# A transformer block with experts: buffers held twice, instruction orders of front and end changed, the last tile's logits as a product of their own

**Trace summary.** One profiled execution on the slowest core, in us unless ns is written; L12 is line 12 of the kernel. 1 busy time (PEld: TensorE's weight loads), 2 busy tenths in 40 slices (PEclk: granted clock), 3 DMA queues, 4 the chain that ended last, 5 costly groups with the idle time before them and its releaser, 6 DMA issues.

```text
span 272.0 us, 8439 instructions
## 1 busy us (share of the span) xinstructions
PE 254.3 (93%) x2994; PEld 193.6 (71%) x2994; DVE 220.2 (81%) x484; ACT 143.4 (53%) x393; POOL 162.9 (60%) x250
## 2 busy tenths in 40 slices
PE   8789889999999999999999999999999999897863
PEld 7569566777677777878777777777778768675642
DVE  3588999998898898989889898989888988877341
ACT  2335556556565656555665755655656564624320
POOL 3066999849385466677692758667875574617000
PEclk9999999999999999999999999999999999999999
DMA  7995000000000000000000000000000000000000
GB/s 210 334 342 180 0 4 4 2 0 22 1 22 4 22 0 23 4 19 2 10 16 0 22 2 19 5 23 2 19 2 23 0 4 22 0 22 1 22 20 19
DMA packets 7528, 9.85 MB, mean 36 GB/s; under 512 B 944, under 2 KB 6208, under 8 KB 7360
## 3 DMA queue, kind: packets, MB, share of 16 engines
q1 hardware_dynamic: 7200, 8.94, 10.2%
q10 hardware_dynamic: 288, 0.39, 0.4%
HBM read 7.22 MB, written 2.11 MB: 34 GB/s over the span
## 4 chain that ended last, share of the span: by engine, by line
PE 81%; DVE 8%; DMA 4%; issue 3%; ACT 1%; SPq 1%; POOL 0%; DVEq 0%; ACTq 0%; POOLq 0%
PE ps L268 39%; PE ps L263 21%; PE ps L336 9%; PE ps L358 5%; PE ps L357 5%; DMA wmod_s<-wmod 4%; DVE ps L954 2%; DVE negm L960 2%; PE ps L408 2%; DVE shifted L966 1%; DVE xn L1006 0%; PE ps L275 0%; ACT hmT L724 0%; POOL rs L1390 0%; DVE hm L1043 0%
## 5 line engine op out<-in xcount | busy, mean ns | idle before, releaser
L1435 POOL TENSOR_SCALAR_AFFINE_SELECT own_p<-expT 128x512 f32<-128x512 f32 x64 | 41.9, 664 | 18.9 <-ACT expT L690 18.8
L1429 POOL TENSOR_SCALAR_AFFINE_SELECT prev_p<-expT 128x512 f32<-128x512 f32 x48 | 32.0, 677 | 33.1 <-ACT expT L690 33.1
L690 ACT ACTIVATE expT<-ps 128x512 f32<-128x512 f32 x64 | 36.7, 596 | 24.8 <-PE ps L263 24.0
L268 PE MATMUL ps<-wqkv_s,hT 128*128 128x512 f32 (+1 forms) x128 | 46.9, 490 | 0.5 <-ACT expT L690 0.3
L966 DVE TENSOR_TENSOR shifted<-ps,negm 128x512 f32<-128x512 f32 x64 | 42.8, 684 | 0.8
L263 PE MATMUL ps<-ident,shifted 128*128 128x128 f32 x256 | 39.3, 277 | 3.5 <-DVE shifted L966 1.9
L960 DVE TENSOR_REDUCE negm<-ps 128x8 f32<-128x1024 f32 x32 | 39.2, 1224 | 2.8
L263 PEld LDWEIGHTS ps<-ident,shifted 128*128 128x128 f32 x256 | 29.1, 141 | 12.4 <-issue 5.6
L268 PE MATMUL ps<-up_s,h2T 128*128 128x264 f32 (+1 forms) x128 | 35.5, 401 | 1.1 <-ACT h2T L632 1.1
L1390 POOL TENSOR_TENSOR rs<-ve,pow_s 128x1 f32<-128x1 f32 x32 | 17.8, 556 | 31.1 <-DVE ve L1001 19.5
L954 DVE COPY_PREDICATED ps<-take_prev,ps 128x1024 f32<-128x1024 uint8 x24 | 29.4, 1223 | 5.0 <-PE ps L336 4.9
(11 more groups left out here) (88 smaller groups left out, 441.3 us busy)
## 6 DMA issues: line engine op xcount, KB each, us to landing
out<-obuf SPq DMA_DIRECT2D x16, 128.0 KB, 1.7
xs<-x SPq DMA_DIRECT2D x3, 512.0 KB, 9.2
wmod_s<-wmod SPq DMA_DIRECT2D x1, 1024.0 KB, 10.2
gates<-gate_rows SPq DMA_DIRECT2D x1, 1024.0 KB, 5.0
wqkv_s<-wqkv SPq DMA_DIRECT2D x1, 512.0 KB, 4.9
up_s<-up_t SPq DMA_DIRECT2D x1, 512.0 KB, 9.5
down_s<-down SPq DMA_DIRECT2D x1, 512.0 KB, 10.5
xs<-x SPq DMA_DIRECT2D x1, 384.0 KB, 8.2
```

What stands on the lines that cost most here:

```text
L268: last = pe.matmul(dst, lhs_t(k), rhs(k), start=(k == 0), stop=(k == parts - 1))
L690: act.activation(expT[:, c, :, :].rearrange("p h q -> p (h q)"), ps[:, B_T[c], :], ACT.Exp).then_inc(a_exp[c], 1)
L1429: pool.affine_select(out=prev_p[:, c, :, :], in_=expT[:, c, :, :], compare_op=ALU.is_ge, fill=0.0, base=-1, pattern=[[0, CH], [-1, P]], ch ...
L1435: pool.affine_select(out=own_p[:, c, :, :], in_=expT[:, c, :, :], compare_op=ALU.is_ge, fill=0.0, base=0, pattern=[[0, CH], [1, P]], chann ...
```

**Starting point.**

| what | value |
|---|---|
| three runs | 273.14, 275.05, 275.36 us; median 275.05 us |
| profiled execution, its own time | 273.92 us |
| its span | 272.0 us |
| TensorE (PE) busy | 254.3 us, 93% |
| VectorE (DVE) busy | 220.2 us, 81% |
| GpSimd (POOL) busy | 162.9 us, 60% |
| ScalarE (ACT) busy | 143.4 us, 53% |
| chain that ended last, by engine | PE 81%, DVE 8%, DMA 4%, issue 3% |

**Computes.**

```python
mod = (silu(c) @ wmod)                      # six vectors of 256 for each batch: sa, ca, ga, sb, cb, gb
ga, gb = sign(g) * max(abs(g), 0.25)
h = layernorm(x) * (1 + ca) + sa
q, k, v = split(h @ Wqkv)                   # 256 x 768
q, k = rope(rmsnorm(q, qw)), rope(rmsnorm(k, kw))   # norm over 256, 16 heads of 16
p = softmax(q @ k.T / 4, mask: 0 <= i - j <= 127)
x = x + ga * ((p @ v) @ Wo)
h = layernorm(x) * (1 + cb) + sb
logits = h @ Wg.T                           # 8 experts
e, prob = argmax and its softmax value
y = (h @ A[e].T) @ Bw[e].T * 4 * prob       # rank 64
x = x + gb * y
```

**Patch.**

1. Nearly all tiles in SBUF between two engines get a second buffer, chosen by `t % 2` (x1 and obuf: four, `t % 4`), and the waits that protect them look back two steps instead of one.
2. The front's orders on all engines and those of tiles 12 to 15 are written anew; the loop over tiles 4 to 11 stays on TensorE. Tile 0's crossed products of the rotation move from GpSimd to VectorE. The rotation tables 2 and 3 are made later, the masks at the very beginning.
3. The matrix of the expert rows and that of the logits come from DRAM as one, in the order 256 expert rows, 8 logits, 8 unused columns of zeros, 256 expert rows.
4. For the last tile the logits are a product of their own, ahead of the expert rows; the rows are masked, transposed and evicted in two halves, and the down product starts with the first.

```diff
@@ buffers and waits, one of many @@
-        shifted = sb("shifted", [P, NC, CH, P])
+        shifted = sb("shifted", [P, 2, NC, CH, P])
...
             def subtract(t, c):
                 n, cc = c // 2, c % 2
-                done(dve, p_sT[c], t - 1)
+                done(dve, p_sT[c], t - 2)
...
@@ loads @@
-            sp.dma_start(up_s[:, :, 0:EXPERTS], gate_t.rearrange("(k p) n -> p k n", p=P)).then_inc(ld_w, 16)
-            sp.dma_start(up_s[:, :, EXPERTS:], up_t.rearrange("(k p) n -> p k n", p=P)).then_inc(ld_w, 16)
+            sp.dma_start(up_s[:, :, :], up_t.rearrange("(k p) n -> p k n", p=P)).then_inc(ld_w, 16)
@@ TensorE, helpers @@
+            def gate_last():
+
+                done(pe, a_h2T, LAST)
+                done(pe, v_sub[NC - 2], LAST)
+                done(pe, v_sub[NC - 1], LAST)
+                project(ps[:, GATE_BANK, 0:EXPERTS], lambda k: h2T[:, LAST % 2, k, :], lambda k: up_s[:, k, HALF_ER:HALF_ER + EXPERTS],
+                        DC, p_gate)
...
+            def hidden_T(t, *after, half=None):
+
+                done(pe, v_hm, t + (half or 0))
+                bank_free(pe, after)
+                flat = hm[:, t % 2, :, :].rearrange("p e r -> p (e r)")
+                part = range(EC) if half is None else range(EC // 2 * half, EC // 2 * (half + 1))
+                bank = 0 if half else B_HM
+                transposes(ps[:, bank, part[0] * P:], [flat[:, k * P:(k + 1) * P] for k in part], p_hm)
 
             def project_down(t, *after):
                 pe.wait_ge(g_fold, folds(t))
                 done(pe, a_hm, t)
                 bank_free(pe, after)
-                project(ps[:, B_DN, 0:D], lambda k: hmT[:, k, :], lambda k: down_g[:, (t // JT) % 2, k, :], EC, p_down)
+                for k in range(EC):
+                    if t == TILES - 1 and k == EC // 2:
+                        done(pe, a_hm, t + 1)
+                    last = pe.matmul(ps[:, B_DN, 0:D], hmT[:, t % 2, k, :], down_g[:, (t // JT) % 2, k, :], start=(k == 0),
+                                     stop=(k == EC - 1))
+                last.then_inc(p_down, 1)
@@ TensorE, front @@
             modulation_rows(0, 7)
-            modulation_T(0, 5)
+            modulation_T(0, 7, (m_shift_s[0], 0))
             x_T(0)
             keep_busy(5, 3)
             queries_keys(0)
             values(0, (a_hT, 0))
-            keep_busy(3, 3)
-            gate_rows(5, (m_cols_s[0], 0))
-            keep_busy(5, 3)
+            keep_busy(12, 3)
+            gate_rows(1)
             x_T(1, (a_v, 0))
-            modulation_rows(1, 7, (m_shift_s[0], 0))
-            keep_busy(3, 3)
+            keep_busy(2, 3)
+            rotated_T(0)
+            keep_busy(6, 3)
+            score_group(0, 0, (m_rows_s, 0))
             queries_keys(1, (a_qk, 0))
+            modulation_rows(1, 7, (m_cols_s[0], 0))
             values(1, (a_hT, 1))
-            keep_busy(4, 3)
-            rotated_T(0, (m_rows_s, 0))
-            keep_busy(6, 3)
-            score_group(0, 0)
+            keep_busy(3, 5, (a_k, 0), (a_q, 0))
+            score_group(0, 1)
             x_T(2, (a_v, 1))
-            keep_busy(12, B_T[1], (a_k, 0), (a_q, 0))
+            keep_busy(3, 5)
+            scores_T(0, 0, (a_qk, 1))
+            keep_busy(2, 5)
+            modulation_T(1, 4, (a_hT, 2))
             scores_T(0, 1, (a_k, 0), (a_q, 0))
-            modulation_T(1, 7, (m_shift_s[1], 0))
-            score_group(0, 1)
-            scores_T(0, 0, (a_qk, 1))
-            rotated_T(1, (a_exp[1], 0))
             queries_keys(2, (a_exp[0], 0))
...
@@ TensorE, end @@
             heads(15, 1)
             up(14, 0, (a_h2T, 14))
             heads_back(15, (a_oT, 15))
-            up(14, 1, (a_exp[0], 15))
+            up(14, 1, (v_hm, 13))
             heads_T(15, (a_exp[2], 15))
+            keep_busy(2, 3, (v_sub[2], 15), (v_sub[3], 15))
             project_heads(15, (a_onT, 15))
             hidden_T(14, (v_on, 15))
+            keep_busy(3, 3)
             project_down(14, (a_hm, 14))
             x1_T(15, (v_hm, 14), (a_lsum, 14))
+            keep_busy(4, 3)
+            gate_last()
             up(15, 0, (a_h2T, 15))
             up(15, 1, (v_hm, 14))
-            hidden_T(15, (v_out, 14))
+            hidden_T(15, (v_out, 14), half=0)
+            hidden_T(15, half=1)
             project_down(15, (a_hm, 15))
@@ VectorE, new, and the front @@
+            def crossed_first():
+                dve.wait_ge(c_rope[0], 6)
+                done(dve, a_qk, 0)
+                dst, src, sin = [a.rearrange("p i (h a d) -> p (i h) a d", h=NH, a=2)
+                                 for a in (t2[:, 0, :, :], qk[:, 0, :, :], sinw[:, 0, :, :])]
+                for a in range(2):
+                    dve.tensor_tensor(dst[:, :, a, :], src[:, :, 1 - a, :], sin[:, :, a, :], ALU.mult).then_inc(g_t2, 1)
...
             dve.memset(ps[:, B_PV, :], 0.0).then_inc(c_zero, 1)
+            take_mask()
+            pair_masks()
             dve.wait_ge(m_exp, 1)
...
             rope_table(0)
-            rope_table(2)
+            mean_squares(0)
             x_stats(1)
             x_mean(1)
+            x_stats(2)
             x_variance(1)
-            mean_squares(0)
-            pair_masks()
-            x_stats(2)
+            x_mean(2)
+            x_stats(3)
+            crossed_first()
             x_normed(1)
+            x_variance(2)
+            rotated(0)
+            x_mean(3)
             gate_values()
-            take_mask()
-            x_mean(2)
-            x_variance(2)
-            x_stats(3)
-            rope_table(3)
-            rotated(0)
-            x_normed(2)
-            x_mean(3)
-            mean_squares(1)
+            rope_table(1)
             x_variance(3)
-            rope_table(1)
             merge(0, 0)
             maximum(0, 0)
             subtract(0, 1)
+            mean_squares(1)
             subtract(0, 0)
...
@@ GpSimd, front @@
+            x_deviation(0)
             fills()
-            x_deviation(0)
+            inverse_rms(0)
             x_deviation(1)
-            inverse_rms(0)
             straight(0)
-            crossed(0)
             x_deviation(2)
             inverse_rms(1)
```

More of the change, by code:

```diff
@@ L28 @@
 HALF_P = P // 2
+LAST = TILES - 1
+GATE_BANK = 1
 NC = NH // CH
@@ L41 @@
 FOLDS = DC + EC
-WARM = 10
+WARM = 8
 QUARTERS = 4
+DEEP = 4
+HALF_ER = ER // 2
+UP_COLS = ER + 2 * EXPERTS
 QROWS = P // QUARTERS
@@ L80, in folds, with build @@
     return FOLDS * (1 + t // JT)
-def build(nc, x, c_t, wmod, wqkv, norms, wo, up_t, down, gate_t, trig, out):
+def build(nc, x, c_t, wmod, wqkv, norms, wo, up_t, down, trig, out):
     x_t = x.rearrange("(n p) d -> n p d", p=P)
@@ L154, in build @@
         prev_p = sb("prev_p", [P, NC, CH, P])
[L155 to L170, removed]
-        lexp = sb("lexp", [P, EXPERTS])
[L172 to L176, removed]
+        oT = sb("oT", [P, 2, NC, P])
+        rden = sb("rden", [P, 2, NH])
+        on = sb("on", [P, 2, NH, HD])
+        onT = sb("onT", [P, 2, DC, P])
+        x1 = sb("x1", [P, DEEP, D])
+        st2 = sb("st2", [P, 2, 6])
+        mv2 = sb("mv2", [P, 2, 2])
+        ve2 = sb("ve2", [P, 2, 1])
+        rs2 = sb("rs2", [P, 2, 1])
+        xn2 = sb("xn2", [P, 2, D])
+        h2T = sb("h2T", [P, 2, DC, P])
+        mx = sb("mx", [P, 2, 1])
+        nmx = sb("nmx", [P, 2, 1])
+        score = sb("score", [P, 2, EXPERTS])
+        best = sb("best", [P, 2, 1])
+        onehot = sb("onehot", [P, 2, EXPERTS])
+        lexp = sb("lexp", [P, EXPERTS])
+        lsum = sb("lsum", [P, 2, 1])
+        psel = sb("psel", [P, 2, 1])
+        hm = sb("hm", [P, 2, EXPERTS, RANK])
+        hmT = sb("hmT", [P, 2, EC, P])
+        obuf = sb("obuf", [P, DEEP, D])
         ld_c, ld_mod, ld_rest, ld_trig = sem("ld_c"), sem("ld_mod"), sem("ld_rest"), sem("ld_trig")
@@ L180, in build @@
         ld_x = [sem(f"ld_x{i}") for i in range(3)]
-        st_out = [sem(f"st_out{i}") for i in range(2)]
+        st_out = [sem(f"st_out{i}") for i in range(DEEP)]
         c_const, c_ident, c_take, c_pick = sem("c_const"), sem("c_ident"), sem("c_take"), sem("c_pick")
@@ L226, in x_of, with logits @@
             return xs[:, t // JT, t % JT, :]
+        def logits(t):
+            return ps[:, B_UP, HALF_ER:HALF_ER + EXPERTS] if t < LAST else ps[:, GATE_BANK, 0:EXPERTS]
         block = ctx.enter_context(nc.Block())
@@ L254, in _ @@
                 done(sp, v_out, t)
-                sp.dma_start(out_t[t], obuf[:, t % 2, :]).then_inc(st_out[t % 2], 16)
-            for i in range(2):
-                sp.wait_ge(st_out[i], 16 * TILES // 2)
+                sp.dma_start(out_t[t], obuf[:, t % DEEP, :]).then_inc(st_out[t % DEEP], 16)
+            for i in range(DEEP):
+                sp.wait_ge(st_out[i], 16 * TILES // DEEP)
         @block.tensor
@@ L300, in x_T @@
                 bank_free(pe, after)
-                transposes(ps[:, B_XT, :], [xn[:, k * P:(k + 1) * P] for k in range(DC)], p_xT)
```

(90 more changed lines are left out.)

544 lines of the change are left out of this document (271 added, 273 removed).

**After the run.** Run time went down by 1.3%.

| | before | changed |
|---|---|---|
| executions | 9 | 9 |
| median | 273.68 us | 271.06 us |
| lowest to highest | 273.08 to 275.36 us | 269.35 to 271.33 us |
| profiled execution, its own time / span | 273.92 / 272.0 us | 271.16 / 269.1 us |
| TensorE busy | 254.3 us, 93% | 256.1 us, 95% |

The ratio of the times is 0.987, 95% interval 0.984 to 0.990: faster by 1.3%, which is 3.6 us of 273.68. It compares means (274.05 and 270.48 us); an execution over 1.5% above its kernel's fastest is left out of such a mean, which was the case once, with 278.38 us among the first experiment's ten. The medians lie only 2.6 us apart, because the executions of both kernels fall into groups: those of the changed kernel are four at 269.35 to 269.90 us and five at 271.06 to 271.33 us, those of the kernel before five at 273.08 to 273.68 us and four at 274.53 to 275.36 us, with nothing between.

What follows compares the result with a forecast made beforehand. The prediction took TensorE to bound the middle, leaving only front and end to gain: 275.05 - 3.8 (front) - 1.4 (last tile) = 269.85 us, predicted as 269.8 us, range 266.8 to 273.0.

Steps and rivals of the forecast that it cites:

- Buffers held twice give nothing in the middle: Middle tiles: TensorE is busy 39.83 of 40 us, so second buffers, or four output buffers, gain nothing.
- The last tile gains 1.4 us: End: logits before expert rows, masking and transposing in halves under the down product; 1.4 us net gain.
- In the front 3.8 us: Front, up to the first scores: 3.3 us of filler goes and some 0.5 us of small waits.
- 30 become 16: Front: filler calls behind the wmod transfer fall from 30 to 16, at 0.237 us a call, gaining 3.3 us.
- the figure of 18 us: Front: tile 0's first scores were put near 18 us, behind the wmod transfer, instead of 23.33 us.
- The other side: First four tiles and ramp down: VectorE becomes the limit, new orders cost a microsecond; about 276 us.
- sits in waits: End: the nine filler calls at the last tile were taken to fall into TensorE's waits.

Runs made afterwards that it cites:

- the first experiment: The kernel before with only the second buffers and the single load of both expert matrices, all instruction orders and warm-up as before: 274.97 us, ratio 1.0013.

**Why the prediction was right in its direction and too large in its front.**

The forecast was 269.8 us by a gain of 5.2 us from 275.05: nothing in the middle, 3.8 us in the front, 1.4 us at the last tile. Measured: 271.06 us against 273.68, by the ratio of the means 3.6 us. That the time itself came within 1.3 us of the forecast is in part luck: the forecast started from 275.05 us, the median of three executions, and from the nine executions' 273.68 us the same terms give 268.5 us.

**Main cause.** The gain comes from the new order of the front and from the last tile's split. With the front's old order (and its ten warm-up calls) put back alone the kernel takes 273.21 us, ratio 0.996 to the kernel before instead of 0.987: the front is worth 2.5 us (2.0 us in the traces). With the last tile whole again it takes 272.16 us, ratio 0.991: the split is worth 1.2 us (1.2 to 1.4 us in the traces), though the intervals of these two ratios overlap. The orders of tiles 12 to 15 cost 0.3 to 0.4 us in the traces.

A part of the gain is in none of the forecast's terms. TensorE's mean granted clock was 0.994 or less in 27 of 49 further executions of the kernel before, which took 275.2 us in the median and the others 273.3 us, and in one of nine of the changed kernel. Without the slower four of its nine measured executions (274.53 to 275.36 us, whose clocks are not on record, but which lie where the low ones do) the mean before is 273.35 us, and the gain 2.9 us instead of 3.6. So what the rarer falls of the clock brought is by my estimate some 0.7 us. Such executions were four of ten with the old front, six of ten with the last tile whole, and none of six in the changed kernel with ten warm-up calls; which part of the change prevents them is not shown.

**"Buffers held twice give nothing in the middle": right.** With the buffers alone the kernel takes 274.97 us, ratio 1.0013 [0.998, 1.005], and a tile of the loop lasts 14.79 us with one buffer or two: TensorE was already busy for 39.83 of 40 us in the loop before, which left a second buffer nothing to give. The Trainium skill, page Perfetto Trace Analysis, section Identifying Performance Opportunities, says that the same gap repeating on the engine that should be saturated can mean too few buffers. The trace is in line with it from the other side: TensorE had no such gap in the loop, and more buffers brought nothing.

**"The last tile gains 1.4 us": right in mechanism and size.** The stretch from the last tile's first product to its last result shrank from 6.80 us (262.50 to 269.30) to 5.58 us (260.81 to 266.39). The logits alone were ready 0.75 us behind the first product's start instead of 1.26 us, which is 0.5 us; from the first mask to the down product it took 1.54 us instead of 2.25, which is the other 0.7 us. The down product now follows the second half's transposes with no wait; before, it waited 0.84 us for ScalarE behind a wait of 1.21 us for VectorE.

**"In the front 3.8 us": the term that was mis-sized.** The step that failed was to take the filler calls that go behind the transfer (30 become 16) for the gain, as if the rest of the front kept pace. The trace shows 2.0 us. The first scores are also no measure of the front: with the old front they came at 23.33 us in one trace and at 22.72 us in another, and tile 1's first group at 33.56 and 33.67 us. Two things took the difference:

- The start. The prediction set the first scores near 18 us; they came at 19.52. It did not price that the warm-up at the very start goes from ten filler calls to eight. In the changed kernel the ten filler instructions around 8 us took 2.34 us, before 1.28 us, and the first products began at 9.90 us instead of 8.78. With ten warm-up calls and nothing else changed they took 1.28 us again, the products began at 8.69 us, the first scores came at 18.30 us, and the last result 1.1 us earlier (265.26 us instead of 266.39). All six executions then lay at 269.63 to 270.15 us instead of in two groups of which the later, five of nine, was at 271.06 to 271.33 us. In the other traces with eight calls the late start came in three of four, in those with ten in none of four. So the figure of 18 us was sound for the order, and the shorter warm-up took over 1 us of it in the traced execution and, by the groups, in about half of the others.
- Tile 1. The first scores came 3.8 us earlier than before, tile 1's first group only 1.4 us. Before, VectorE summed tile 1's rotated queries and keys from 28.06 to 29.16 us, and tile 1's scores waited in TensorE's order behind tile 0's second group, whose last subtraction ended at 33.42 us. In the changed kernel the sum began only at 29.09 us, behind a wait of VectorE for GpSimd, and its transposes, its copy and the scores followed directly: tile 1's way had not become shorter, and it now sets the time there. With tile 1's product set ahead of tile 0's scores the summands were ready at 26.93 us, VectorE was busy with tile 0 until 29.93 us, and the kernel got no faster (ratio 0.988). With one VectorE step of 1.23 us and eight filler calls left out besides, the second score group came 1.3 us sooner, but 0.2 us reached the end: making VectorE's last rotation table, now beside GpSimd's work, took 2.65 us instead of 1.47, and TensorE waited 1.10 us for tile 0's second norm behind it. What is won at one place of the front is lost at the next; no single engine could be named as the limit.

With the start even, the new front against the old one is 3.2 us in the traces (last result 268.44 us with the old front, 265.26 us with the new front and ten warm-up calls), so the 3.8 us were then 0.6 us too many. The ratios say the same: 0.996 with the old front and 0.985 with the new one and ten calls, 3.1 us.

**The other side.** "VectorE becomes the limit of the first tiles, and the ramp down costs a microsecond" happened in small: VectorE is one of the ways that stopped the front's gain, and the orders of tiles 12 to 15 lost 0.4 us. At tile 12 the changed kernel waits 0.57 us for VectorE's sum before the transposes of tile 13's keys, since they now stand ahead of the product for tile 14. How the 0.4 us divide among the steps of these tiles was not followed.

**Filler at the end "sits in waits": right as far as the trace shows.** The last four filler calls of the changed kernel ran from 259.62 to 260.68 us, while ScalarE was still copying the last tile's input (259.95 to 260.75 us); before, TensorE stood idle there for 1.13 us. With the last tile whole and the same filler, the profiled execution shows that waits there can cost more than their length: after waits of 1.21 and 0.84 us TensorE was granted half its clock (0.66 on average from 265 to 270 us) and the down product took 3.52 us instead of 1.96. Six of that kernel's ten executions had a mean clock of 0.994 or less, with the split one of nine. No kernel without the filler alone was run, so its share is open.

**What to carry to other kernels.**

A second buffer pays only where the engine that sets the time waits for the first: here that engine was busy for 39.83 of 40 us, and two of everything gave a ratio of 1.0013, which is no change. When an order is searched anew for an earlier start, follow the second and third tile as well as the first, and expect that the gain shrinks to what the next way allows. Filler at the start is not free to cut: with two warm-up calls less, five of nine executions ended over 1.1 us behind the other four, and with the two calls back none of six did. Ask also whether a kernel's times fall into groups before a median of three is taken as the starting point.

**What the runs showed of the hardware.**

TensorE's rate at the start is seen in durations, not in the granted clock of the profile: between 6 and 10 us the clock reads 1.00 in the changed kernel, while ten filler instructions took 2.34 us, 0.234 us each, as slow as the first sixteen (3.79 us, 0.237 us each), and in the kernel before 1.28 us. That is nearly a factor of two, and I read it as the step between 1.2 and 2.4 GHz. The Trainium skill, page TensorE: Matmul & The Clock Gate, section Part 1: The HAM clock gate, says that TensorE starts at half its clock, that activity releases it, and that the moment varies from run to run. The traces agree: with the same instructions up to there, the ten took 2.34 us in the kernel with tile 1's product early and 1.28 us in the one that also left out a VectorE step at 20 us, and that moved all that follows by 1.2 to 1.4 us.

VectorE's instructions with two SBUF inputs and GpSimd's slowed each other. The same step, one product of a rotation table, in two places of the kernel before; at 9.94 us GpSimd was idle, at 18.31 us it was making two products (timelines of DVE and POOL):

```profile
9.94 0.42 DVE L1060 TENSOR_TENSOR cosw<-normw,trig_s 128x256 f32<-128x256 f32 x1 [4.20 <-DMA normw<-norms]
...
18.31 0.96 DVE L1060 TENSOR_TENSOR cosw<-normw,trig_s 128x256 f32<-128x256 f32 x1
```

```profile
17.59 1.40 POOL L1422 TENSOR_TENSOR t<-qk,sinw 128x256 f32<-128x256 f32 x2
```

And tile 0's rotation, split over both engines, in the changed kernel:

```profile
14.71 1.83 DVE L980 TENSOR_TENSOR t<-qk,sinw 128x256 f32<-128x256 f32 x2 [0.27 <-ACT qk L687]
```

```profile
14.76 1.51 POOL L1463 TENSOR_TENSOR t<-qk,cosw 128x512 f32<-128x512 f32 x1 [0.27 <-ACT qk L687]
```

VectorE's two crossed products took 1.83 us while GpSimd multiplied for 1.51 us, where GpSimd's product took 1.31 us in the kernel before with no such step beside it. The rotated sum of 512 columns took 0.68 us with GpSimd idle (at 20.34 us in the kernel before) and 1.10 us beside GpSimd's selections. It is not always VectorE that pays: at 37.89 us in the changed kernel its sum took 0.68 us beside products of GpSimd, and one of those took 1.18 us instead of 0.72. The Trainium skill, page SBUF — State Buffer, section Who interferes with whom, says that a VectorE instruction with two SBUF inputs contends with a GpSimd instruction that reads SBUF; the traces agree. So splitting tile 0's rotation over the two engines probably gave less than the durations alone promise; the move by itself was not tried.
